# GNN layer with a mixture of experts: the expert shares spread by DMA instead of by TensorE, and the node pass's squares two tiles behind

### What is the reference?

```python
# x: 10000 x 512, 10000 edges; B, norm of a batch over all nodes; LN, layer norm of a row
h = LN(x)
xn = B1(h)
agg = segment_sum(xn[src], dst) / max(deg, 1)
conv = relu(agg @ W_conv + b_conv)
z = B2(conv + attention_of_first_64_rows + h)         # needs sum(z) and sum(z * z) over all nodes
x = x + z

y = LN(x)
logits = y @ Wg + bg                                  # 8 experts
w, at = top_k(logits, 2); w = softmax(w)
comb = sum_k w_k * onehot(at_k)                       # the shares: nodes x 8
hid_e = relu(y @ W1_e + b1_e)                         # 64 wide for each expert e
out = sum_e comb_e * (hid_e @ W2_e + b2_e)
out = out + 0.5 * (relu(y @ Ws1 + bs1) @ Ws2 + bs2)
return x + out
```

### What was edited?

The shares of group i+1 are worked out in step i: its gate is done there, behind output tile 2. At the start of step i+1 they are transposed, written as 8 rows to DRAM and read back by two DMAs, each with 64 partitions that all read the same rows; the matmuls `spread`, their matrix and the tables behind it go. The product reads `share` from SBUF. The load of z is issued behind the read. GpSimd's scaling of z waits until the shares are worked out. In the node pass the square comes two tiles behind the layer norm instead of one.

```diff
@@ -1285,15 +1283,6 @@
                                         base=-2 * NE, pattern=[[0, 1]], channel_multiplier=1))
         nc.gpsimd.affine_select(out=takes_low[:], in_=takes_low[:], compare_op=ALU.not_equal, fill=0.0,
                                 base=-3 * NE, pattern=[[0, 1]], channel_multiplier=1).then_inc(tables, 1)
-        nc.gpsimd.memset(pick[0][:], 1.0)
-        po.then(nc.gpsimd.memset(pick[1][:], 1.0))
-        for k in range(2):
-            po.then(nc.gpsimd.affine_select(out=pick[k][:], in_=pick[k][:], compare_op=ALU.is_ge, fill=0.0,
-                                            base=k * NE * F, pattern=[[P, HC], [1, P]], channel_multiplier=-F))
-            last = nc.gpsimd.affine_select(out=pick[k][:], in_=pick[k][:], compare_op=ALU.is_ge, fill=0.0,
-                                           base=F - 1 - k * NE * F, pattern=[[-P, HC], [-1, P]],
-                                           channel_multiplier=F)
-        last.then_inc(tables, 1)
...
@@ -1355,13 +1344,14 @@
             tiles = tiles_of(i)
             for tile in range(len(tiles)):
                 layernorm(i, tile)
-                if tile > 0:
-                    square(i, tile - 1)
+                if tile > 1:
+                    square(i, tile - 2)
                 elif i > 0:
-                    square(i - 1, len(tiles_of(i - 1)) - 1)
+                    square(i - 1, len(tiles_of(i - 1)) - 2 + tile)
                 if tile == 1 and i + 1 < NG:
                     transposed_flags(i + 1)
             split_high(i)
+        square(NG - 1, len(tiles) - 2)
         square(NG - 1, len(tiles) - 1)
...
@@ -1525,13 +1511,15 @@
                 if i + 1 < NG and tile == 1:
                     flag_transposes(i + 1)
                 add_z(i, tile)
-                if on_pool(tile):
-                    add_square(i, tile - 1)
-                if i + 1 < NG and tile == 1:
-                    for ahead in range(len(tiles_of(i + 1))):
-                        bias(i + 1, ahead)
-            if not on_pool(len(tiles) - 1):
-                add_square(i, len(tiles) - 1)
+                if tile == 1:
+                    if i + 1 < NG:
+                        for ahead in range(len(tiles_of(i + 1))):
+                            bias(i + 1, ahead)
+                    if i > 0:
+                        add_square(i - 1, 2)
+            add_square(i, 0)
+        if not on_pool(len(tiles) - 2):
+            add_square(NG - 1, len(tiles) - 2)
         pe.wait_ge(pool_summed, POOL_SQUARES + 1)
         nc.tensor.matmul(square_bank[0:1, :], ones2[:], square_sum[:], start=False, stop=True, skip_group_check=True
...
@@ -1589,15 +1578,17 @@
     ln_rstd, ln_shift = sb("ln_rstd", [P, GT]), sb("ln_shift", [P, GT])
     y = sb("y", [P, GT, D])
     y_high, y_low = sb("y_high", [P, 2, DC, GN], F32R), sb("y_low", [P, 2, DC, GN], F32R)
-    logits_T = sb("logits_T", [NE, GN])
+    of_expert = sb("of_expert", [EXACT + NE, GN])
+    logits_T, comb_T = of_expert[0:NE], of_expert[EXACT:EXACT + NE]
+    share = sb("share", [P, HC, GN])
     top, top_at = sb("top", [P, GT, 8]), sb("top_at", [P, GT, 8], U32)
     top_no = sb("top_no", [P, GT, 8])
     gap, ratio = sb("gap", [P, GT, 1]), sb("ratio", [P, GT, 1])
     weight = [sb(f"weight{k}", [P, GT, 1]) for k in range(2)]
     chosen = [sb(f"chosen{k}", [P, GT, NE]) for k in range(2)]
-    comb = sb("comb", [P, GT, NE])
     comb_high = sb("comb_high", [P, GT, NE], F32R)
     comb_in = sb("comb_in", [P, GT, P])
...
@@ -1650,6 +1641,19 @@
             sp.dma_start(z_in[:, s, 0:len(tiles), :],
                          zbuf[bass.ds(i * GN, len(tiles) * P), :].rearrange("(t p) d -> p t d", p=P)
                          ).then_inc(z_loaded[s], 16)
+
+        def spread_shares(i, s):
+
+            width = sum(group_tiles(z, i))
+            sp.wait_ge(comb_ready, i + 1)
+            sp.dma_start(shares[s, :, 0:width], comb_T[:, 0:width]).then_inc(share_saved, 16)
+
+            wait_unless_first(sp, product_ready, HC * i)
+            sp.wait_ge(share_saved, 16 * i + 16)
+            for e in range(2):
+                sp.dma_start(share[e * HALF:(e + 1) * HALF, :, 0:width],
+                             shares[s].rearrange("(c e) n -> e c n", e=2)[e, :, 0:width].partition_broadcast(HALF)
+                             ).then_inc(share_loaded, 16)
...
@@ -1663,6 +1667,7 @@
         def step(i, r):
             if next_group(z, i, 2):
                 load_x(i + 2, (r + 2) % 4)
+            spread_shares(i, r % 2)
             if next_group(z, i, 3):
                 load_z(i + 3, (r + 1) % 2)
...
@@ -1707,6 +1712,7 @@
                 nc.gpsimd.tensor_tensor(hid_low[:, s, c, 0:width], product[:, c % 2, 0:width],
                                         hid_high[:, s, c, 0:width], ALU.subtract).then_inc(hid_low_ready, 1)
 
+            pool.wait_ge(comb_in_ready, i + 1)
             if next_group(z, i, 2):
                 scale(i + 2, s)
...
                                      t_bank[tile % 2][:].rearrange("p (c n) -> p c n", c=DC)[:, :, 0:n],
                                      ACT.Copy).then_inc(y_high_ready, 1)
 
+        def gate_and_shared(i, s):
+            width = sum(group_tiles(z, i))
+            act.wait_ge(gate_done, i + 1)
+            nc.scalar.activation(logits_T[:, 0:width], gate_bank[0:NE, 0:width], ACT.Identity,
+                                 bias=b_hidden[0:NE, SH:CH]).then_inc(logits_ready, 1)
+
+            wait_unless_first(act, shared_low, i)
+            nc.scalar.activation(shared_relu[HALF:P, 0:width], gate_bank[HALF:P, 0:width], ACT.Relu,
+                                 bias=b_hidden[HALF:P, SH:CH]).then_inc(shared_ready, 1)
+
+        def shared_parts(i, s):
+            width = sum(group_tiles(z, i))
+            wait_unless_first(act, out_done, count_of(i - 1, 0))
+            act.wait_ge(shared_ready, i + 1)
+            nc.scalar.activation(hid_low[HALF:P, s, SH, 0:width], shared_relu[HALF:P, 0:width], ACT.Copy)
+            nc.scalar.activation(hid_high[HALF:P, s, SH, 0:width], shared_relu[HALF:P, 0:width], ACT.Copy
+                                 ).then_inc(shared_high, 1)
+
+        def ratios(i):
+            nt = len(group_tiles(z, i))
+            act.wait_ge(gap_ready, i + 1)
+            nc.scalar.activation(ratio[:, 0:nt], gap[:, 0:nt], ACT.Exp).then_inc(ratio_ready, 1)
+
         layernorm(0, 0, range(GT))
         for tile in range(GT):
...
+        gate_and_shared(0, 0)
+        shared_parts(0, 0)
+        ratios(0)
...
             relu(0)
             if isinstance(i, int) and i == 0:
                 layernorm(1, 1, (0, 1))
             if more:
                 high(i + 1, 1 - s, 0)
                 high(i + 1, 1 - s, 1)
-            act.wait_ge(gap_ready, i + 1)
-            nc.scalar.activation(ratio[:, 0:nt], gap[:, 0:nt], ACT.Exp).then_inc(ratio_ready, 1)
+            act.wait_ge(comb_transposed, i + 1)
+            wait_unless_first(act, share_saved, 16 * i)
+            nc.scalar.activation(comb_T[:, 0:width], gate_bank[EXACT:EXACT + NE, 0:width], ACT.Copy
+                                 ).then_inc(comb_ready, 1)
+            nc.scalar.activation(hid_low[0:COMB, s, SH, 0:width], gate_bank[0:COMB, 0:width], ACT.Copy)
             if more:
                 layernorm(i + 1, (r + 1) % 4, (2, 3))
-            act.wait_ge(comb_transposed, i + 1)
-            nc.scalar.activation(hid_low[0:COMB, s, SH, 0:width], gate_bank[0:COMB, 0:width], ACT.Copy
-                                 ).then_inc(comb_ready, 1)
-            if more:
                 high(i + 1, 1 - s, 2)
+                high(i + 1, 1 - s, 3)
             relu(1)
             hidden_high(0)
+            hidden_high(1)
             if more:
-                high(i + 1, 1 - s, 3)
+                gate_and_shared(i + 1, 1 - s)
             relu(2)
-            hidden_high(1)
+            if more:
+                ratios(i + 1)
             hidden_high(2)
+            if more:
+                shared_parts(i + 1, 1 - s)
             if next_group(z, i, 2):
                 layernorm(i + 2, (r + 2) % 4, (0, 1))
...
@@ -1860,6 +1885,12 @@
                                         y_high[:, s, :, tile * P:tile * P + n], ALU.subtract
                                         ).then_inc(y_low_ready, 1)
 
+        def shared_rest(i, s):
+            width = sum(group_tiles(z, i))
+            dve.wait_ge(shared_high, i + 1)
+            nc.vector.tensor_tensor(hid_high[0:HALF, s, SH, 0:width], shared_relu[HALF:P, 0:width],
+                                    hid_high[HALF:P, s, SH, 0:width], ALU.subtract).then_inc(shared_low, 1)
...
@@ -1951,36 +1957,71 @@
             nc.vector.tensor_copy(comb_in[:, 0:nt, 2 * NE:3 * NE], comb_high[:, 0:nt])
             nc.vector.tensor_tensor(comb_in[:, 0:nt, NE:2 * NE], comb[:, 0:nt], comb_high[:, 0:nt],
                                     ALU.subtract).then_inc(comb_in_ready, 1)
...
```

(143 more changed lines are left out.)

### Where does the old version spend its time?

One profiled execution on the slowest core, in us unless ns is written; L12 is line 12 of the kernel. 1 busy time (PEld: TensorE's weight loads), 2 busy tenths in 40 slices (PEclk: granted clock), 3 DMA queues, 4 the chain that ended last, 5 costly groups with the idle time before them and its releaser, 6 DMA issues. The chain is left out here.

```text
span 1341.6 us, 16634 instructions
## 1 busy us (share of the span) xinstructions
PE 1201.0 (90%) x5315; PEld 830.3 (62%) x5315; DVE 911.1 (68%) x2393; ACT 648.4 (48%) x1050; POOL 626.3 (47%) x509
## 2 busy tenths in 40 slices
PE   5978899999999968688854899999999999999998
PEld 1412477777788832122113788888888888888886
DVE  7576777767677627588868777776667777777632
ACT  3464656655566605577633444444444444444431
POOL 5798466767677532133243333343444333434310
PEclk9989999999999988899986999999999999999999
DMA  9999488877787649999823022223233222222111
GB/s 347 372 338 316 153 218 149 154 149 143 144 146 145 100 72 279 345 399 391 282 109 126 32 94 95 95 95 122 103 124 122 94 95 94 94 94 87 69 43 48
DMA packets 116222, 217.24 MB, mean 162 GB/s; under 512 B 14649, under 2 KB 19797, under 8 KB 116144
## 3 DMA queue, kind: packets, MB, share of 16 engines
q1 hardware_dynamic: 98224, 173.72, 37.0%
q0 software_dynamic: 17920, 42.61, 17.6%
HBM read 133.69 MB, written 82.62 MB: 161 GB/s over the span
## 5 line engine op out<-in xcount | busy, mean ns | idle before, releaser
L1707 POOL TENSOR_TENSOR hid_low<-work,hid_high 128x512 fp32r<-128x512 f32 (+1 forms) x80 | 108.0, 1350 | 365.8 <-ACT hid_high L1758 365.8
L468 POOL DMA_INDIRECT gsum<-arena,scatter_at x80 | 128.5, 1607 | 87.4 <-issue 87.4
L2009 PE MATMUL bank<-y_high,w_in_high 128*128 128x512 f32 (+1 forms) x400 | 160.2, 400 | 1.4 <-DVE y_low L1858 1.4
L2050 PE MATMUL bank<-w_out_high,hid_high 128*128 128x512 f32 (+1 forms) x395 | 157.5, 399 | 0.7 <-issue 0.7
L2009 PE MATMUL bank<-y_high,w_in_low 128*128 128x512 f32 (+1 forms) x400 | 156.9, 392 | 0.0
L2009 PE MATMUL bank<-y_low,w_in_high 128*128 128x512 f32 (+1 forms) x400 | 156.7, 392 | 0.0
L1008 PE MATMUL bank<-w_high,sum_high 128*128 128x512 f32 x320 | 125.4, 392 | 1.0 <-DVE w_low L826 1.0
L1008 PE MATMUL bank<-w_low,sum_high 128*128 128x512 f32 x320 | 125.6, 393 | 0.0
L1008 PE MATMUL bank<-w_high,sum_low 128*128 128x512 f32 x320 | 125.5, 392 | 0.0
L2050 PE MATMUL bank<-w_out_low,hid_high 128*128 128x512 f32 (+1 forms) x316 | 124.9, 395 | 0.0
L2050 PE MATMUL bank<-w_out_high,hid_low 128*128 128x512 f32 (+1 forms) x316 | 124.9, 395 | 0.0
(11 more groups left out here) (274 smaller groups left out, 2767.5 us busy)
## 6 DMA issues: line engine op xcount, KB each, us to landing
ring<-in_x SPq DMA_DIRECT2D x55, 1024.0 KB, 10.3
gsum<-zeros SPq DMA_DIRECT2D x20, 1056.0 KB, 13.7
sum_in<-gsum SPq DMA_DIRECT2D x19, 1056.0 KB, 8.6
out<-ring SPq DMA_DIRECT2D x19, 1024.0 KB, 4.3
ring<-zbuf SPq DMA_DIRECT2D x17, 1024.0 KB, 7.7
zbuf<-ring SPq DMA_DIRECT2D x15, 1024.0 KB, 6.7
dst_row<-in_dst SPq DMA_DIRECT2D x39, 128.0 KB, 4.3
zbuf<-z_late SPq DMA_DIRECT2D x2, 1024.0 KB, 11.9
```

What stands on the lines that cost most here:

```text
L468: nc.gpsimd.indirect_dma_start(gsum[:, :], bass.IndirectOffsetOnAxis(ap=scatter_at[:, j % 4, b:b + 1], axis=0), rows_out[:, j % 4, b, :], ...
L1707: nc.gpsimd.tensor_tensor(hid_low[:, s, c, 0:width], product[:, c % 2, 0:width], hid_high[:, s, c, 0:width], ALU.subtract).then_inc(hid_lo ...
L2009: last = nc.tensor.matmul(psum[:, 0:width], w[:, k, c * P:(c + 1) * P], m[:, s, k, 0:width], start=(k == 0 and m is y_high and w is w_in_h ...
L2050: last = nc.tensor.matmul(out_bank[tile % 2][0:n, :], m[:, s, k, at], w[:, k, :], start=(k == SH and m is hid_high), stop=(k == order[-1] ...
```

### What were the times without the change?

| What | Value |
|---|---|
| three runs, median (lowest to highest) | 1344.52 us (1344.38 to 1348.38) |
| profiled execution, own time | 1343.55 us |
| its span in the trace | 1341.6 us |
| TensorE busy, of the span | 90% |
| VectorE, ScalarE, GpSimd busy | 68%, 48%, 47% |
| matmuls of the hidden units and the gate (L2009), share of the chain that ended last | 20% |
| matmuls of the output (L2050), share of that chain | 19% |
| load of z in the expert pass (ring<-zbuf), 1 MB, issue to landing | 7.7 us |
| load of x in all passes (ring<-in_x), 1 MB, issue to landing | 10.3 us |
| store of the output (out<-ring), 1 MB, issue to landing | 4.3 us |

### What happened to the run time?

Slower: a run takes 1.6% more time than it did.

| What | Before | After |
|---|---|---|
| median (lowest to highest) | 1345.26 us (1344.38 to 1348.38) | 1368.01 us (1366.26 to 1369.78) |
| ratio, 95% interval | | 1.0164 [1.0146, 1.0183] |
| span of the profiled execution | 1341.6 us | 1364.7 us |
| first combination of the node pass starts | 509.5 us | 513.8 us |
| first addition of z in the expert pass starts | 700.15 us | 710.59 us |

The profile's 23.1 us split into three: 4.3 us come ahead of the node pass, 6.1 us in it (196.8 us against 190.65), 12.7 us in the expert pass (654.1 against 641.4). The code ahead of the first combination is the same in both but for the dropped tables, which GpSimd made at 501 to 505 us.

The account below looks back on a forecast made before the run. The prediction took TensorE to bound the expert pass, at 30.57 us a step. It summed 1344.5 - 17 (spreads removed) + 3 (fill) - 2 (node pass) = 1328.5 us and predicted 1328 us, range 1319 to 1343.

Parts of the forecast that it names:

- What the removed matmuls give: Expert pass: four one-matmul spreads leave each step's TensorE chain, 0.23 us each, 0.92 us a step, in all about 17 us.
- The landing of the shares: Expert pass: with the small store and a 7.7 us transfer, the shares are there an estimated 15 us into the step.
- that full steps would stay bound by TensorE: Expert pass: despite the shares' way through DRAM, TensorE should still limit full steps, which took 30.57 us before.
- little slack: Expert pass: VectorE's last product about 4 us into the next step, outputs that need it reached at about 7 us.
- The fill: Start of the expert pass: nothing hides the round trip; first product about 4 us later, 3 us of it showing.
- The node pass: ScalarE's 1.22 us tile wait mostly becomes a longer wait for the flags; with dropped tables, 2 us less.
- The strongest way to the other side: Expert pass: late shares delay VectorE's last product; steps wait 1.5 us or more, about 1355 us; chance of slower 0.12.

### Why was the prediction wrong?

The prediction was 1328 us, 1319 to 1343; the kernel takes 1368.01 us (ratio 1.0164).

**The main cause: the shares come back from DRAM too late, and the next ones depend on them.** With the shares' loads made early from other data, the same bytes moved and as many products made, the kernel took 0.9872 of the time before instead of 1.0164; a full step went from 31.68 to 29.57 us. That the shares are computed a step ahead doesn't give slack: they are transposed and sent only in the step that uses them, and VectorE works out the next ones behind the products of the present ones.

**What the removed matmuls give: right for a step.** The prediction had 0.92 us a step for the four matmuls; with the latency out of the way a step is 1.00 us shorter than before (29.57 against 30.57), and TensorE is busy for 279.97 of 280 us. The whole expert pass is then 23.9 us shorter (617.5 against 641.4), where the prediction had 17. Fourteen full steps give 14.0 us of it. The steps behind them give 10.6, where the prediction had some 5, and no run takes that part apart.

**The landing of the shares, and that full steps would stay bound by TensorE: wrong, and this is the step that failed.** I put the shares at 15 us into the step, from one transfer of 7.7 us "with the small store before it". From the first matmul of a step's hidden units to the landing it was 17.4 to 20.3 us in ten full steps. The small store is not small in time: 16 KB took 4.52 us, because it was issued 0.4 us after 1 MB of x; issued ahead of x it took 1.48. The Trainium skill, page DMA: Bandwidth & Descriptors, section on queues, rings and completion order, says that descriptors of one queue are consumed in ring order on each DMA engine; the save's 4.52 and 1.48 us agree with that. I also counted "little slack" from VectorE's rows for one step. That count came out: the last product ended 3.4 us into the next step (at 1053.2 us, with the step's first matmul at 1049.8), where I had about 4. What I never did was to follow the work round from one step's shares to the next. That loop takes 31.35 us in the trace: read 6.9, VectorE 14.3, store of the output 4.4, issue of the load of x that waits for it 0.4, save 4.5, issue 0.6, and 0.2 of small gaps. It beats TensorE's 29.6 us.

**What late shares cost beyond the wait: missed.** They reach TensorE by ScalarE too, which evicts the next gate only behind two operations that wait for products. And the second product of a step took 1.79 us instead of 0.69, as GpSimd had begun on the first one 0.4 us ahead of it; that is 1.1 us of the loop. With the eviction moved ahead of the two waiting operations the kernel took 1.0051 of the time before, TensorE no longer waited for the gate, and the slow product was gone too, but a step still took 31.06 us; with the save ahead of x instead the kernel took 1.0030 (the save's median went from 4.85 to 1.48 us, but that of the read, now behind x, from 6.9 to 9.4), and with both moves 0.9980, with a step of 30.09 us. Each mends a part, and neither removes the round trip.

**The fill: about right.** I let the first products start 4 us later and 3 us of it show. Counted from the expert pass's first addition, the first product starts 2.3 us later (46.2 us against 43.9). From that addition to the first output store it is 87.4 us, 82.6 before and 83.3 with early shares. The store stands later in a step than before, so the comparison with early shares is the fair one: by it the round trip costs the fill 4.1 us.

**The node pass: wrong sign.** I expected 2 us less. ScalarE's wait for a tile did turn into a longer wait for the flags, as said (3.58 us, where the two waits were 1.22 and 1.03). But the move also put GpSimd's additions onto VectorE's subtractions for the low parts of the weights (0.68 to 1.76 us) and further onto the combination behind each (1.01 to 1.63 us), and took them off another (1.17 to 0.69 us). That is 1.22 us more, and a step of the node pass that splits weights went from 8.4 to 9.6 us. With this alone the kernel is slower by 0.40%, 5.4 us [3.2, 7.6]. The Trainium skill, page SBUF — State Buffer, section SBUF: two separate sides, calls the port pair that VectorE (with two inputs in SBUF) and GpSimd share "an exclusive lock, not a bandwidth split", and says that the one that starts first has it for its whole instruction. The rows of the node pass agree: VectorE's operation began second and ended about 0.55 us after GpSimd's. A row of the expert pass with early shares doesn't: VectorE's product began 0.38 us after GpSimd's subtraction and still took its usual 0.69 us, and GpSimd's was the longer one. So the start times alone don't tell which of the two waits.

**The strongest way to the other side was the one that came true in its direction**: late shares that hold VectorE back. Its price of 1.5 us or more lost where 0.92 was saved gave 1355 us. Against TensorE's own 29.57 us a step loses 2.11 us, and the node pass's 5.4 us and the fill come on top. Its path was another: the wait was not for the last product but for the next gate, and round the loop through the store and the save.

### What carries over to other kernels?

When a value takes a detour through DRAM, sum the loop from one use to the next: the issue queue in front of the small transfer, both landings, and all the work that the next value waits for. If the sum is above the bound engine's step, it sets the step, however much of it overlaps. A small transfer issued ahead of a bulk one lands sooner, but count what then stands behind the bulk one: here the read lost 2.5 of the 3.4 us that the save gained. And before moving work in time look at what VectorE and GpSimd will then do at the same moment; it was worth 1.1 us a step in one place and 1.2 in the other.

### What did the runs show of the hardware that was not expected?

- TensorE's clock pays a second time for a wait. In the changed kernel TensorE idled 2.31 us up to 1012.23 us; then the granted clock fell, with matmuls queued one behind the other, from 1.00 (2.4 GHz) to about half (1.2 GHz) and back. It did so four times in the full steps, behind waits of 1.50, 2.31, 2.07 and 2.50 us. The end of the wait, and windows of the kernel after, with the granted clock ahead of the last two columns:

```profile
1012.23 0.38 PE L2065 MATMUL bank<-ident,of_expert 8*128 8x8 f32 x4 [2.31 <-ACT shared_relu L1754]
...
1006.00:1013.00 7.00, 4.69 (x23) 3.55 (x22) 6.46 (x9) 3.20 (x5) 2.88 (x2) 1.00 0.31 116
1013.00:1015.50 2.50, 2.50 (x9) 1.98 (x8) 2.26 (x13) 0.00 (x0) 0.40 (x1) 0.61 0.00 0
1015.50:1017.00 1.50, 1.50 (x5) 1.11 (x5) 1.47 (x12) 0.21 (x1) 0.60 (x1) 0.51 0.00 0
1017.00:1031.00 14.00, 14.00 (x73) 11.69 (x72) 8.09 (x22) 9.97 (x16) 7.59 (x6) 1.00 0.43 151
```

  A matmul started every 0.43 us there instead of every 0.23, over some 3.5 us, so I estimate that such a dip costs about 1.6 us more (3.5 - 3.5 x 0.23 / 0.43).
- A save of 16 KB from SBUF to DRAM takes 1.45 to 1.67 us from issue to landing on a queue with nothing in front (23 of 24 saves on the chains of the two kernels that issue it ahead of x; one took 2.64), and 4.4 to 5.2 us when issued 0.4 us behind a load of 1 MB (12 saves of the changed kernel).
